# First cross attention of a two-layer decoder: value tiles of the lead in the score banks, and another split of the last group's sums and quotients

## The diff under test

The value tiles of the lead no longer take a place in the order of the three slots: tile i is made in one of the four banks of the score slots, with a pair of semaphores of its own, and TensorE waits for the copy of tile i - 4 ahead of tile i, and for all 14 copies ahead of the first two score tiles. In the last group GpSimd adds nine tiles instead of twelve; TensorE sums tiles 10, 11 and 12 over the partitions straight from the exponentials, into the same bank as the rest. The last group's quotients are made in two halves of 256 columns, each behind two of the four reciprocals, and each half of the output product waits for its own.

```diff
--- before.py
+++ after.py
@@ -718,7 +718,7 @@
     number, count = {}, 0
     last = [("out", GROUPS - 2, 1), ("sum", GROUPS - 1), ("out", GROUPS - 1, 0), ("out", GROUPS - 1, 1)]
     for name in first + [n for g in range(GROUPS) for n in order_of(g)] + last:
-        if name[0] in ("q", "k", "v", "max", "shift", "sum", "out"):
+        if name[0] in ("q", "k", "max", "shift", "sum", "out"):
             number[name] = count
             count += 1
 
@@ -754,6 +754,7 @@
         s_hi, s_nm, s_sh, s_pa = m.sem("x0_high"), m.sem("x0_negmax"), m.sem("x0_shift"), m.sem("x0_added")
         s_oc, s_rc, s_on = m.sem("x0_outcopied"), m.sem("x0_recip"), m.sem("x0_normed")
         s_wo, s_bo, s_res, s_stat = m.sem("x0_wo"), m.sem("x0_bo"), m.sem("x0_biasadded"), m.sem("x0_stats")
+        s_vfull, s_vcopied = m.sem("x0_valuefull"), m.sem("x0_valuecopied")
 
         def bank(name):
             return pM[number[name] % 3]
@@ -769,6 +770,9 @@
 
         def wait_emptied(eng, name):
             eng.wait_ge(s_free[number[name] % 3], number[name] // 3 + 1)
+
+        def value_bank(i):
+            return pST[i // 2 % 2][:, i % 2, :]
 
         def rows(kt):
             return min(P, CTX - kt * P)
@@ -830,7 +834,7 @@
                 for t in range(NT):
                     nc.gpsimd.tensor_tensor(G.xN[:, t, :], G.xN[:, t, :], bo[:, :], ALU.add).then_inc(s_res, 1)
                 for g in range(GROUPS):
-                    for kt in range(1, NK):
+                    for kt in range(1, NK if g < GROUPS - 1 else NK - 3):
                         n, r = g * NK + kt, rows(kt)
                         pool.wait_ge(s_ex, n + 1)
                         total = acc[g % 2]
@@ -866,12 +870,14 @@
 
                 def project_v(name):
                     _, t, a = name
-                    r = rows(t)
+                    r, i = rows(t), later.index(name)
                     pe_.wait_ge(s_wv, 32)
+                    if i >= 4:
+                        pe_.wait_ge(s_vcopied, i - 3)
                     for j in range(2):
-                        mm = nc.tensor.matmul(bank(name)[0:r, :], ctxT[:, j, t * P:t * P + r], acc[j][0:CJ, a, :],
+                        mm = nc.tensor.matmul(value_bank(i)[0:r, :], ctxT[:, j, t * P:t * P + r], acc[j][0:CJ, a, :],
                                               start=(j == 0), stop=(j == 1))
-                    filled(mm, name)
+                    mm.then_inc(s_vfull, 1)
 
                 def maximum(name):
                     i = name[1]
@@ -891,16 +897,23 @@
 
                 def total(name):
                     g = name[1]
-                    pe_.wait_ge(s_pa, (NK - 1) * (g + 1))
+                    alone = 3 if g == GROUPS - 1 else 0
+                    for kt in range(NK - alone, NK):
+                        r, n = rows(kt), g * NK + kt
+                        pe_.wait_ge(s_ex, n + 1)
+                        for a in range(2):
+                            nc.tensor.matmul(bank(name)[64 * a:64 * a + 64, :], G.ones[0:r, 0:64], pr[n % NP][0:r, a, :],
+                                             start=(kt == NK - alone), stop=False)
+                    pe_.wait_ge(s_pa, (NK - 1) * (g + 1) - alone)
                     for a in range(2):
                         mm = nc.tensor.matmul(bank(name)[64 * a:64 * a + 64, :], G.ones[:, 0:64], acc[g % 2][:, a, :],
-                                              start=True, stop=True)
+                                              start=(alone == 0), stop=True)
                     filled(mm, name)
 
                 def out(name):
                     _, g, h = name
                     pe_.wait_ge(s_wo, 16)
-                    pe_.wait_ge(s_on, g + 1)
+                    pe_.wait_ge(s_on, g + 1 + (h if g == GROUPS - 1 else 0))
                     for i in range(2):
                         c = (2 * h + i) * P
                         mm = nc.tensor.matmul(bank(name)[:, i * D:(i + 1) * D], on[g % 2][:, c:c + P], wo[:, g // 4, :],
@@ -910,7 +923,7 @@
                 def unit(name):
                     if number[name] >= 3:
                         pe_.wait_ge(s_free[number[name] % 3], number[name] // 3)
-                    {"q": project_q, "k": project_k, "v": project_v, "max": maximum, "shift": shift, "sum": total, "out": out}[name[0]](name)
+                    {"q": project_q, "k": project_k, "max": maximum, "shift": shift, "sum": total, "out": out}[name[0]](name)
 
                 def scores(n):
                     g, kt = n // NK, n % NK
@@ -918,6 +931,8 @@
                         pe_.wait_ge(s_sh, 32 * (g + 1))
                     if n >= 2:
                         pe_.wait_ge(s_ex, n - 1)
+                    else:
+                        pe_.wait_ge(s_vcopied, len(later))
                     r, b = rows(kt), g // 4 % 2
                     c = slice(kt * P, kt * P + r)
                     products = ((kh[b][:, c], qh[g % 3]), (kl[b][:, c], qh[g % 3]), (kh[b][:, c], ql[g % 3]),
@@ -931,9 +946,6 @@
 
                 def values(n):
                     g, kt = n // NK, n % NK
-                    if g == 0 and kt >= 6:
-                        wait_emptied(pe_, ("v", kt, 0))
-                        wait_emptied(pe_, ("v", kt, 1))
                     pe_.wait_ge(s_ex, n + 1)
                     if kt == 0 and g >= 1:
                         pe_.wait_ge(s_oc, g)
@@ -946,7 +958,10 @@
 
                 pe_.wait_ge(s_set, 5)
                 for name in first:
-                    unit(name)
+                    if name[0] == "v":
+                        project_v(name)
+                    else:
+                        unit(name)
                 for g in range(GROUPS):
                     for name in order_of(g):
                         if name[0] == "scores":
@@ -1048,9 +1063,14 @@
                         else:
                             unit(name)
                 unit(last[0])
-                for i in range(4):
-                    reciprocals(GROUPS - 1, i)
-                normalise(GROUPS - 1)
+                for h in range(2):
+                    reciprocals(GROUPS - 1, 2 * h)
+                    reciprocals(GROUPS - 1, 2 * h + 1)
+                    c = slice(256 * h, 256 * h + 256)
+                    dve.wait_ge(s_rc, 4 * GROUPS - 2 + 2 * h)
+                    dve.wait_ge(s_oc, GROUPS)
+                    wait_filled(dve, ("out", GROUPS - 3, 1))
+                    nc.vector.tensor_tensor(on[(GROUPS - 1) % 2][:, c], oc[:, c], rc[:, c], ALU.mult).then_inc(s_on, 1)
                 for name in last[2:]:
                     unit(name)
 
@@ -1096,10 +1116,10 @@
                         high(name)
                     elif name[0] == "v":
                         _, t, a = name
-                        r = rows(t)
-                        wait_filled(act, name)
-                        emptied(nc.scalar.activation(v_all[0:r, t, a * 512:(a + 1) * 512], bank(name)[0:r, :], ACT.Copy),
-                                name)
+                        r, i = rows(t), later.index(name)
+                        act.wait_ge(s_vfull, i + 1)
+                        nc.scalar.activation(v_all[0:r, t, a * 512:(a + 1) * 512], value_bank(i)[0:r, :], ACT.Copy)\
+                            .then_inc(s_vcopied, 1)
                 for g in range(GROUPS):
                     for name in order_of(g):
                         if name[0] == "scores":
```

## The computation

```python
q = (x @ w_q).reshape(B, SQ, N_HEADS, D_HEAD)
k = (cond @ w_k).reshape(B, SKV, N_HEADS, D_HEAD)
v = (cond @ w_v).reshape(B, SKV, N_HEADS, D_HEAD)
attn = jnp.einsum('bqhd,bkhd->bhqk', q, k) * D_HEAD ** (-0.5)
attn = jax.nn.softmax(attn, axis=-1)
out = jnp.einsum('bhqk,bkhd->bqhd', attn, v).reshape(B, SQ, N_HEADS * D_HEAD)
return out @ w_out + b_out
```

## The kernel as it stood

| | |
|---|---|
| runs, us | 3361.8, 3368.96, 3370.19: median 3368.96 |
| profiled execution, us | 3361.29, span 3359.5 |
| busy share of the span | PE 91%, DVE 71%, POOL 52%, ACT 51% |
| lead, 763 to 804 us of the span | PE 36.84 us busy of 41, DVE 20.63, granted clock 1.00 |
| 1917 to 1935 us (end of the last group, barrier, next stage) | PE 5.73 us busy of 18, granted clock 0.54 |
| first and last value tile of the lead start | 761.64, 801.64 |
| VectorE reduction of one maximum in the lead | 1.54 us for three in a row |
| product of the group before the last, second half, on TensorE | 1914.36, 1.13 us |
| a pair of value tiles (L943) on TensorE near the end | 1.94 us |
| last addition into `xN` | 1930.25, 0.69 us |

### One profiled run, no edit

How to read it: one execution, slowest core, us unless ns; L and a number is a source line. 1 busy time by engine, 2 the same in 40 slices (tenths; PEclk the granted TensorE clock), 3 DMA queues, 4 the chain that set the end, 5 groups by cost and what they waited for, 6 DMA issues and landing times. The chain is left out here.

```text
span 3359.5 us, 62575 instructions
## 1 busy us (share of the span) xinstructions
PE 3055.7 (91%) x24201; PEld 1779.1 (53%) x24201; DVE 2373.0 (71%) x4987; ACT 1697.8 (51%) x2102; POOL 1735.9 (52%) x1163
## 2 busy tenths in 40 slices
PE   7999999989999999999999827779989999999797
PEld 3666666654555555555555406646654434444346
DVE  5999999945676666776667382175448979888418
ACT  3888888843444444444444322222325756666641
POOL 5999999924878788787888802223440000000002
PEclk9999999989999999999999958979988999999898
DMA  2000000020000000000000076610021201210101
GB/s 69 9 2 2 2 2 2 27 55 3 4 1 4 1 4 4 1 4 1 4 1 1 1 236 195 168 41 1 1 45 18 28 9 23 28 21 2 34 1 38
DMA packets 65530, 91.51 MB, mean 27 GB/s; under 512 B 9586, under 2 KB 55539, under 8 KB 64371
## 3 DMA queue, kind: packets, MB, share of 16 engines
q1 hardware_dynamic: 61682, 83.17, 9.8%
q0 software_dynamic: 3072, 4.34, 0.7%
q10 hardware_dynamic: 512, 0.26, 0.0%
HBM read 62.34 MB, written 10.65 MB: 22 GB/s over the span
## 5 line engine op out<-in xcount | busy, mean ns | idle before, releaser
L980 DVE TENSOR_REDUCE x0hm<-x0pM 128x1 f32<-128x400 f32 (+1 forms) x1024 | 536.6, 568 | 211.8 <-PE x0pM L884 203.5
L434 POOL TENSOR_SCALAR rows<-rows,mb 128x1024 bf16<-128x1024 bf16 x512 | 568.0, 1121 | 96.5 <-DVE mb L382 96.5
L376 DVE TENSOR_SCALAR_CACHE_REDUCE rows<-pS 128x1024 bf16<-128x1024 f32 x512 | 605.6, 1208 | 2.0 <-PE pS L312 1.5
L445 ACT ACTIVATE prT<-pP 128x1024 bf16<-128x1024 bf16 x512 | 522.3, 1024 | 109.9 <-PE pP L323 92.4
L1445 DVE TENSOR_REDUCE x1hm<-x1pM 128x1 f32<-128x400 f32 (+1 forms) x1024 | 518.9, 566 | 67.5 <-PE x1pM L1331 64.1
L1564 ACT ACTIVATE x1pr<-x1pST 128x1024 f32<-128x1024 f32 (+1 forms) x416 | 403.9, 1022 | 216.1 <-PE x1pST L1383 216.0
L844 POOL TENSOR_TENSOR x0acc<-x0acc,o_nat 128x1024 f32<-128x1024 f32 (+1 forms) x176 | 422.1, 2398 | 84.7 <-ACT o_nat L1091 64.9
L844 POOL TENSOR_TENSOR x0acc<-x0acc,x0pr 128x1024 f32<-128x1024 f32 (+1 forms) x176 | 421.7, 2396 | 83.7 <-ACT x0pr L1091 61.6
L2678 POOL MEMSET f_tri<- 128x128 f32 x1 | 0.2, 209 | 676.2 <-POOLq L1236 676.2
L1331 PE MATMUL x1pM<-x1sk,x1sq 64*128 64x400 f32 (+1 forms) x1024 | 321.9, 443 | 15.0 <-DVE x1ql L1436 4.1
L1091 ACT ACTIVATE x0pr<-x0pST 128x1024 f32<-128x1024 f32 (+1 forms) x208 | 211.9, 1027 | 234.3 <-PE x0pST L928 230.4
(11 more groups left out here) (367 smaller groups left out, 5072.1 us busy)
## 6 DMA issues: line engine op xcount, KB each, us to landing
m_w<-in_moe_w1T SPq DMA_DIRECT2D x16, 1024.0 KB, 11.4
m_w<-in_moe_w2T SPq DMA_DIRECT2D x16, 1024.0 KB, 8.4
acc_d<-m_zero SPq DMA_DIRECT2D x8, 514.0 KB, 8.2
m_acc<-acc_d SPq DMA_DIRECT2D x8, 514.0 KB, 5.6
x1sq<-x1qh SPq DMA_DIRECT2D x32, 128.0 KB, 4.0
x1sk<-x1kh SPq DMA_DIRECT2D x32, 100.1 KB, 3.6
rows_d<-m_xr SPq DMA_DIRECT2D x1, 2176.0 KB, 7.8
g_xN<-in_x SPq DMA_DIRECT2D x1, 2048.0 KB, 8.4
```

The costliest lines, as they stand in the source:

```text
L376: nc.vector.tensor_scalar(rows[u][:, half * 1024:(half + 1) * 1024], pS[half][:, :], 1.0, None, ALU.mult, ALU.max, accum_out=mx[u][:, half ...
L434: nc.gpsimd.tensor_scalar(r, r, -1.0, mb[u][:, 0:1], ALU.mult, ALU.add).then_inc(s_df, 1)
L445: nc.scalar.activation(prT[u][:, half * 8:(half + 1) * 8, :], pP[half][:, :, :], ACT.Exp, scale=-1.0 / HD ** 0.5).then_inc(s_ex, 1)
L980: emptied(nc.vector.tensor_reduce(hm[g % 2][:, a, t, i % 8 // 2:i % 8 // 2 + 1], bank(name)[:, 0:w], AX.X, ALU.max, negate=True), name)
```

## On the chip

The edit hardly moved the run time (-0.43%).

| | before | after |
|---|---|---|
| median of 6 runs each, us | 3363.82 (3361.8 to 3370.19) | 3350.49 (3343.9 to 3353.9) |
| ratio | | 0.9957, 95% interval 0.9945 to 0.9968 |
| profiled execution, us; its span | 3361.29; 3359.5 | 3343.9; 3341.9 |

A forecast was written before the change was run, and what follows sets the result against it. TensorE and the three slots were taken to set the lead's pace, on a serial path ending at a barrier. Lead 7.3 plus tail 4.0 gave 11.3 us, 3368.96 to 3357.7, stated as 3356.5 us, range 3349 to 3363.

The forecast's parts named there:

- The lead: Start of the first cross attention: period falls from 3.05 to 2.5 us, thirteen periods at 0.56 us give 7.3 us.
- The tail: Behind the last values: 2.4 us from sums ending sooner, 1.6 us from quotients and output product by halves, 4.0 us.
- The score stage behind the lead waits for the same things as before: Score products following the lead: their waits are unchanged and long met; no gain or loss was given for them.
- The strongest way to a slower kernel: Denser lead gets the low clock (0.54), its TensorE work takes 25 us more, time 3382 us; chance of slower 0.04.
- The sum: Whole kernel: lead 7.3 us and tail 4.0 us together save 11.3 us, from 3368.96 to 3357.7 us.

## Afterwards

### Why the prediction was right, point by point

**The cause.** The change makes the kernel 0.43% faster, in two places on one serial path: 7.0 us in the lead, since TensorE no longer waits for ScalarE's copy of each value tile ahead of the third maximum, and 3.9 us in the tail behind the last group's values. Together they are 10.9 of the 14.5 us of the ratio; the rest is taken up below. Each place was timed by itself: with the new lead alone the ratio to the kernel before is 0.9983 (0.9974 to 0.9991) and the lead takes 33.0 us instead of 40.0; with the new tail alone it is 0.9986 (0.9977 to 0.9995) and the tail takes 12.95 us instead of 16.86. With only the wait for the copy put back into the changed kernel, the lead took 40.0 us again and the ratio was 0.9983 (0.9974 to 0.9992).

**The lead was forecast at 7.3 us; 7.0 came.** The forecast was read from one period: 1.91 us for the tile, then the third maximum 0.2 us behind the pair instead of 0.76, then 0.38 us, in all 2.5 us. The measured period is 2.47, and VectorE's three reductions, 1.54 us as before, fit into it. The slip is in the count: thirteen periods were multiplied, but one of them holds the transposition of the shifts, and it fell only from 3.51 to 3.40 us; there the maximum behind the transposition now waits 0.46 us for VectorE. Twelve times 0.57 and that 0.1 are 7.0. The pair is what makes the floor so low: two products of 64 rows, one on each half of the partitions, take 0.45 us together, as one does, and with a third, on the same half as the first, it is 0.63. The Trainium skill has this in "TensorE: Matmul & The Clock Gate", "Part 3: Packing small matmuls — row/col tiling": products on different row groups run at the same time. The trace agrees, with 0.45 us for one and for two.

**The tail was forecast at 2.4 + 1.6 = 4.0 us; 2.45 + 1.46 = 3.9 came.** From TensorE's last product of the group before to the first reciprocal it was 7.85 us and is 5.40. GpSimd's additions, which had set the start of the sum, are over before TensorE is free, so the sum over what GpSimd added starts 1.5 us sooner, although three tiles are summed ahead of it. The other 0.95 us is TensorE's clock: that sum took 1.98 us at a granted clock of 0.50 (1.2 GHz) behind 4.07 us of idleness, and takes 1.03 us at 1.00 (2.4 GHz) now. The forecast had this in it without saying so, as it priced all four tiles at 0.86 us. Four times 0.86 from 1915.5 is 1918.9 and not its 1919.1; measured, the four took 3.6 us from the end of the product ahead of them, which comes to the same 1919.1. From the first reciprocal to the barrier it was 9.01 us and is 7.55: the first half of the output product hides behind the second pair of reciprocals. The second half was put at 1.9 us for the low clock and took 2.05 at 0.50; the first took 1.10 at 1.00, though TensorE had been idle for 3.04 us between the sums and it. The two shares of the tail are read from rows; they were not run apart.

**"The score stage behind the lead waits for the same things as before" was right of the waits, and the stretch still took 10.4 us instead of 7.9.** The strongest way to a slower kernel had been a low clock in the denser lead, priced at 25 us. The lead kept 1.00, with TensorE busy for 32.55 of 33.01 us; the low clock came right behind it and cost 2.5 us in both profiles of the changed kernel. The change is not needed for it: the kernel with the old lead and the new tail took 7.9 us there in one execution and 10.4 in the next, and the changed kernel with the old pace put back took 10.1 and 8.8. That a faster lead makes it more frequent isn't excluded: the three profiles with the fast lead all had it in full, of the five with the old pace two had it in full, one for about half as long and two not. In all of them TensorE did single maxima at VectorE's pace for some 2 us just before. The Trainium skill says in "TensorE: Matmul & The Clock Gate", "Part 1: The HAM clock gate (the "warmup" mystery)", that the monitor's period runs freely and doesn't start with the kernel, so that the same kernel meets it in other phases from run to run. By that rule executions may differ as these do, but no run here shows the phase, so the cause of the difference stays open.

**The sum was forecast at 11.3 us, from 3368.96.** The six runs of before have a median of 3363.82, so 5 us of the difference between old median and new time are the first three runs' scatter; the forecast took 1.2 us off for it and said 3356.5, and the time came 6.0 us below that. By the ratio the change is worth 14.5 us, 10.8 to 18.5; the forecast 11.3 lies inside.

**Some of the gain is located nowhere.** The two parts timed alone give 0.9983 x 0.9986 = 0.9969, 10.4 us, just outside the direct interval and compatible with it once their own intervals are counted. The rows give 10.9 us less what the clock takes, 8.1 us in the first two profiles. So 4 to 6 us of the 14.5 are not located; at the interval's lower end, 10.8, it is less than 3. A gain behind the barrier, where the code is unchanged, is neither shown nor excluded. That stretch took 1420.0 and 1427.8 us in two profiles of the changed kernel and 1422.9 with the lead alone, against 1428.3 in that of the kernel before, 1431.9 and 1426.7 with the tail alone, and 1428.2 and 1430.3 with the wait put back. The three with the fast lead are shorter by 5.5 us on average. But the two shortest, 1420.0 and 1422.9, come from executions that were the fastest of their kernels, 6.6 and 6.4 us under the medians. And the same changed kernel reached the second cross attention 531.8 us behind the barrier in one profile and 539.1 in the other, with 535.0 in the kernel before: the scatter of one kernel is as large as the difference looked for.

### What to carry to other kernels

When several kinds of work share a ring of slots, look for the one whose consumer is slowest to come: here a value tile kept a slot for 1.98 us of products and 0.60 us of copy while the maxima needed it, and banks that have no user yet at that point cost nothing. Behind the last group of a stage nothing hides a slow helper or a whole-tile step: give the last additions to the engine that is idle there, and cut the steps so that the next engine starts on the first half. Such a wait can cost twice: here TensorE's products behind it also ran at the low clock, 1.98 us instead of 1.03. For gains of a few microseconds in 3,000, add up the stretches that the change touches and time each part alone: two single profiles differed by 17.6 us, of which the stage explained 8.1.

### What the runs showed of the hardware

The granted clock fell from 2.4 to 1.2 GHz though in the 5 us before TensorE was idle for 0.49 us at most at a time. In the changed kernel's profile it was 1.00 in the 5 us from the last value tile to the first scores, with 4.37 of 5.01 us busy, and 0.50 to 0.52 in the six 1 us slices behind; in the kernel before, with 4.46 of 4.91 us busy, it stayed at 1.00. The rows ahead of the fall are products of 64 rows and 400 columns, one at a time, each waiting for a reduction; the kernel before has such rows too:

```profile
796.38 2.54 PE L890 MATMUL x0pM<-x0kh,x0qh 64*128 64x400 f32 x5 [0.49 <-DVE x0hm L995]
798.41 0.93 PE L943 MATMUL x0pST<-x0qh,x0kh 64*128 64x512 f32 x2
798.95 0.82 PE L943 MATMUL x0pST<-x0qh,x0kl 64*128 64x512 f32 x2
```

The score products behind come in pairs without gaps. At the low level the pairs start 0.43 us apart, 0.23 us in the profile of the kernel before.

The low clock does not follow the idleness right ahead of a product alone. In the changed kernel's tail TensorE did the first half of the output product at 1.00 behind 3.04 us of idleness, and the second at 0.50 behind 1.03 us.
